# Old cache blocks of seven of sixteen attention groups go through a DRAM copy made during the expert blocks

### Which function is being tuned?

```python
# layer 1: 32 experts, 4 of them for each token; layer 2, attention:
q = rope(rms(x @ Wq)); k = rope(rms(x @ Wk)); v = x @ Wv    # 8 query heads, 4 key heads, 32 wide
pos = kv_lens[:, None] + arange(T)
blk = take_along_axis(block_tables, pos // 16, axis=1)
k_blocks = k_blocks.at[blk, :, pos % 16, :].set(k)           # new tokens are written into the cache
v_blocks = v_blocks.at[blk, :, pos % 16, :].set(v)
k_all, v_all = k_blocks[block_tables], v_blocks[block_tables]
allowed = (kpos <= pos) & (kpos > pos - 128)                 # window of 128 tokens
p = softmax(where(allowed, q @ k_all.T * SCALE, -inf))
out = (p @ v_all) @ Wo
```

### What was edited?

Groups 3, 5, 7, 9, 11, 13 and 15 are now "copied". In the block loop GpSimd gathers their old rows, 22 at a time, into `yT`, and SyncE stores 44 rows at a time from there into the new DRAM tensor `win_d`. In attention a copied group gathers its changed rows into window slot 3 and scatters them over their places in `win_d`; SyncE then loads the turned layout straight from `win_d` with two transfers. The other nine groups share slots 0 to 2. The index of an old row that is changed anyway is now out of bounds, so that no gather moves it; VectorE works out these indices and the places in `win_d` in four more instructions. The turn of group 0 is issued by the queues of SyncE and ScalarE, four transfers each. ScalarE waits for the last copy before it writes the queries into `yT` (`qT`).

```diff
 QKLINKS = 5
+COPIED = list(range(3, NT, 2))
+TURNED_ROWS = [g for g in range(NT) if g not in COPIED]
 MAGIC = 1.5 * 2 ** 23
...
         sent_d = nc.dram_tensor("sent_d", (SPARE1 + P, ROWW), F32).ap()
+        win_d = nc.dram_tensor("win_d", (len(COPIED) * BPT * WK, 2 * KW), F32).ap()
         back_d = nc.dram_tensor("back_d", (PAIRS, D), F32).ap()
...
         new_i = sb("new_i", [BPT * WB, NT], I32)
+        HALF_WIN = BPT * WB // 2
+        win2_i = sb("win2_i", [HALF_WIN, NT], I32)
+        pat_i = sb("pat_i", [BPT * WB, len(COPIED)], I32)
         tok_i = sb("tok_i", [P, NT], I32)
...
+        def slot(g):
+            return 3 if g in COPIED else TURNED_ROWS.index(g) % 3
+
+        def nth(g):
+            return COPIED.index(g) if g in COPIED else TURNED_ROWS.index(g) // 3
+
         def turned(g):
-            return loaded(g % TPC) + TURNED * (g // TPC + (1 if g % TPC else 0))
+            return loaded(slot(g)) + (32 * (nth(g) + 1) if g in COPIED else TURNED * (nth(g) + (1 if slot(g) else 0)))
+
+        def got_old(g):
+            return 16 * (TPC + (2 * len(COPIED) if g in COPIED else 0) + nth(g) + 1)
         def got_new(g):
-            return landed(g % TPC) + 16 * (g // TPC + 1) + LATER * (g // TPC if g % TPC else max(g // TPC - 1, 0))
+            before = 0 if g in COPIED else LATER * (nth(g) if slot(g) else max(nth(g) - 1, 0))
+            return landed(slot(g)) + 16 * (nth(g) + 1) + before
         def turned_later(g):
-            return landed(g % TPC) + 16 * (g // TPC + 1) + LATER * (g // TPC + (1 if g % TPC else 0))
+            return landed(slot(g)) + 16 * (nth(g) + 1) + LATER * (nth(g) + (1 if slot(g) else 0))
+
+        def copied_in(i):
+            return 16 * (TPC + i + 1)
+
+        def copied_out(n):
+            return 32 + 16 * (n + 1)
+
+        COPY_IN_AT = {4 + 5 * i: i for i in range(2 * len(COPIED))}
+        COPY_OUT_AT = {4 + 21 + 2 * 5 * n: n for n in range(len(COPIED))}
+        LAST = [max(g for g in range(NT) if slot(g) == j) for j in range(4)]
+        win_rows = win_d.rearrange("(r o) n -> r (o n)", o=BLOCK)
+        win_keys = win_d.rearrange("(m q x) n -> m x q n", q=BPT, x=WK)
+
+        def bounce(n, r0, r1):
+            p0 = n % 2 * 64
+            return yT[:, :, :].rearrange("p k n -> p (k n)")[p0 + r0:p0 + r1, :]
         L1.into0, L1.gone0 = [-16 * len(range(j, FIRSTS, AHEAD)) for j in range(AHEAD)], [0] * ORING
-        L3.into0 = [turned(NT - TPC + j) for j in range(AHEAD)]
-        L3.gone0 = [turned_later(NT - TPC + j) for j in range(ORING)]
+        L3.into0 = [turned(g) for g in LAST]
+        L3.gone0 = [got_new(g) if g in COPIED else turned_later(g) for g in LAST]
         gu3 = a["gu3"].rearrange("p (g k n) -> p g k n", g=2, k=KD)
...
         def window(g):
-            return (g % 2) * 64, (g // 2) % 2
+            return slot(g) % 2 * 64, slot(g) // 2
...
                 sp.dma_start(tok_i[:, :], tok_d.rearrange("(i b) t -> (b t) i", b=BPT)).then_inc(s["tokld"], 16)
+            sp.dma_start(win2_i[:, :], win_i[HALF_WIN:2 * HALF_WIN, :]).then_inc(s["tokld"], 16)
...
             for b in range(FIRSTS, NBK):
+                if b in COPY_OUT_AT:
+                    n = COPY_OUT_AT[b]
+                    sp.wait_ge(s["gold3"], copied_in(2 * n + 1))
+                    if n >= 1:
+                        sp.wait_ge(s["tabld"], copied_out(n - 1))
+                    sp.dma_start(win_rows[n * BPT * WB:(n + 1) * BPT * WB, :], bounce(n, 0, BPT * WB)).then_inc(s["tabld"], 16)
                 sp_block(sp, L1, b)
...
             for g in range(NT):
-                t = g % TPC
+                t = slot(g)
                 sp.wait_ge(s["gone%d" % t], got_new(g))
...
                     sp.wait_ge(s["o_ps"], O_CREDIT + BPT * (g - KV2 + 1))
+                if g in COPIED:
+                    if g > COPIED[0]:
+                        sp.wait_ge(s["into3"], turned(g - 2))
+                    for h, (x0, x1) in enumerate(((0, 96), (96, WK))):
+                        sp.dma_start(kv2[g % KV2][0:x1 - x0, h, :, :], win_keys[nth(g)][x0:x1, :, :])\
+                            .then_inc(s["into3"], 16)
+                    continue
                 if g == 0:
                     for q, name in enumerate(FIRST):
-                        for h in range(2):
-                            sp.dma_start(*rows_of(g, h, q)).then_inc(s[name], 16)
+                        sp.dma_start(*rows_of(0, 0, q)).then_inc(s[name], 16)
                     continue
...
                 pool_block(pool, L1, b)
+                if b in COPY_IN_AT:
+                    i = COPY_IN_AT[b]
+                    n, r0 = i // 2, i % 2 * HALF_WIN
+                    if i >= 1:
+                        pool.wait_ge(s["gold3"], copied_in(i - 1))
+                    if i % 2 == 0 and n >= 2:
+                        pool.wait_ge(s["tabld"], copied_out(n - 2))
+                    if i == 0:
+                        pool.wait_ge(s["tokld"], 48)
+                    index = (win_i, win2_i)[i % 2]
+                    gather(bounce(n, r0, r0 + HALF_WIN), a["cache"], index[0:HALF_WIN, COPIED[n]:COPIED[n] + 1], s["gold3"],
+                           bounds_check=NROWS - 1, oob_is_err=False)
...
                 gather((early, big)[half][p0:p0 + BPT * WB, 0:ROW], a["cache"], win_i[0:BPT * WB, g:g + 1],
-                       s["gold%d" % (g % TPC)])
+                       s["gold%d" % slot(g)], bounds_check=NROWS - 1, oob_is_err=False)
+
+            def changed_rows(g):
+                p0, half = window(g)
+                if g > COPIED[0]:
+                    pool.wait_ge(s["gone3"], got_new(g - 2))
+                gather((early, big)[half][p0:p0 + BPT * WB, 0:ROW], newblk, new_i[0:BPT * WB, g:g + 1], s["gold3"],
+                       bounds_check=SEGS - 1, oob_is_err=False)
+
+            def put_changed(g):
+                p0, half = window(g)
+                pool.wait_ge(s["gold3"], got_old(g))
+                nc.gpsimd.indirect_dma_start(
+                    out=win_rows, out_offset=bass.IndirectOffsetOnAxis(ap=pat_i[0:BPT * WB, nth(g):nth(g) + 1], axis=0),
+                    in_=(early, big)[half][p0:p0 + BPT * WB, 0:ROW], in_offset=None,
+                    bounds_check=len(COPIED) * BPT * WB - 1, oob_is_err=False).then_inc(s["gone3"], 16)
             def new_rows(g):
-                t = g % TPC
+                t = slot(g)
                 p0, half = window(g)
-                pool.wait_ge(s["gold%d" % t], 16 * (TPC + g // TPC + 1))
+                pool.wait_ge(s["gold%d" % t], got_old(g))
                 gather((early, big)[half][p0:p0 + BPT * WB, 0:ROW], newblk, new_i[0:BPT * WB, g:g + 1], s["gone%d" % t],
...
             def turn_rows(g):
-                t = g % TPC
+                t = slot(g)
                 pool.wait_ge(s["gone%d" % t], got_new(g))
...
             pool.wait_ge(s["segst"], 32)
-            pool.wait_ge(s["tokld"], 32)
+            pool.wait_ge(s["tokld"], 48)
             for c in range(NCH):
...
                     old_rows(2)
-                    old_rows(3)
             pool.wait_ge(s["scattered"], 16 * NT)
-            for g in range(TPC):
+            pool.wait_ge(s["tabld"], copied_out(len(COPIED) - 1))
+            for g in range(3):
                 new_rows(g)
+            changed_rows(3)
             pool.wait_ge(s["qkv_end"], 1)
...
             pool.wait_ge(s["fint_sb"], 2)
-            for g in range(1, TPC):
-                turn_rows(g)
+            turn_rows(1)
+            turn_rows(2)
+            put_changed(3)
             def next_rows(g):
-                t = g % TPC
-                if g == TPC:
+                before = TURNED_ROWS[TURNED_ROWS.index(g) - 3]
+                if before == 0:
                     for name in FIRST:
...
                 else:
-                    pool.wait_ge(s["into%d" % t], turned(g - TPC))
-                    pool.wait_ge(s["gone%d" % t], turned_later(g - TPC))
+                    pool.wait_ge(s["into%d" % slot(g)], turned(before))
+                    pool.wait_ge(s["gone%d" % slot(g)], turned_later(before))
                 old_rows(g)
-            next_rows(TPC)
-            next_rows(TPC + 1)
-            for g in range(TPC, NT):
-                new_rows(g)
-                if g > TPC:
-                    turn_rows(g - 1)
+            next_rows(4)
+            next_rows(6)
+            new_rows(4)
+            for g in range(4, NT, 2):
+                changed_rows(g + 1)
+                turn_rows(g)
                 if g + 2 < NT:
-                    next_rows(g + 2)
-            turn_rows(NT - 1)
+                    new_rows(g + 2)
+                if g + 4 < NT:
+                    next_rows(g + 4)
+                put_changed(g + 1)
...
             def queries_out(c):
+                if c == 0:
+                    act.wait_ge(s["tabld"], copied_out(len(COPIED) - 1))
                 act.wait_ge(s["qps_ready"], c + 1)
...
```

(18 more changed lines are left out.)

### Where does the old version spend its time?

One profiled execution on the slowest core, in us unless ns is written; L12 is line 12 of the kernel. 1 busy time (PEld: TensorE's weight loads), 2 busy tenths in 40 slices (PEclk: granted clock), 3 DMA queues, 4 the chain that ended last, 5 costly groups with the idle time before them and its releaser, 6 DMA issues.

```text
span 1055.8 us, 17313 instructions
## 1 busy us (share of the span) xinstructions
PE 860.9 (82%) x5173; PEld 669.7 (63%) x5173; DVE 569.6 (54%) x1669; ACT 363.4 (34%) x1001; POOL 386.8 (37%) x411
## 2 busy tenths in 40 slices
PE   2999998812899995785267787998998989999976
PEld 1787786612788884653256566877646657777765
DVE  5647886550677765277046666954353444443322
ACT  3435242420344442112146566841153232222210
POOL 7200626375566665553523342200047103433000
PEclk9999999965999998988569888996998999999998
DMA  9143205598545552852568788600142203332131
GB/s 345 34 160 80 72 22 182 199 250 229 165 144 154 154 155 91 251 197 68 112 143 166 157 174 166 163 2 1 54 152 107 81 10 90 101 99 85 37 100 60
DMA packets 67243, 132.24 MB, mean 125 GB/s; under 512 B 19652, under 2 KB 48733, under 8 KB 64163
## 3 DMA queue, kind: packets, MB, share of 16 engines
q1 hardware_dynamic: 45747, 74.75, 23.9%
q0 software_dynamic: 20960, 54.53, 19.3%
q10 hardware_dynamic: 448, 1.86, 0.7%
HBM read 87.39 MB, written 43.30 MB: 124 GB/s over the span
## 4 chain that ended last, share of the span: by engine, by line
PE 30%; DMA 9%; DVE 6%; issue 3%; ACT 2%; SPq 1%; POOL 1%; DVEq 0%; POOLq 0%; ACTq 0%
PE ps L458 9%; PE ps L736 5%; PE ps L754 3%; DMA big<-newblk,new_i 2%; DMA big<-big 2%; PE ps L2403 2%; PE ps L2358 1%; PE ps L2255 1%; PE ps L2297 1%; DMA big<-early 1%; SPq L987 1%; DMA early<-in_cache,win_i 1%; DMA early<-big 1%; DMA big<-in_cache,win_i 1%; DVE work L1834 1%
## 5 line engine op out<-in xcount | busy, mean ns | idle before, releaser
L820 POOL DMA_INDIRECT sent_d<-mid,slot_i x88 | 98.7, 1122 | 114.7 <-DVE mid L619 68.8
L811 POOL DMA_INDIRECT back_d<-early,mid x95 | 94.7, 996 | 59.2 <-issue 43.6
L754 PE MATMUL ps<-early 96*128 (+1 forms) x346 | 98.1, 384 | 0.0
L492 DVE TENSOR_TENSOR hidl<-work,hidh 128x512 fp32r<-128x512 f32 (+1 forms) x56 | 38.8, 693 | 99.3 <-ACT hidh L485 99.3
L765 ACT ACTIVATE early<-ps 128x256 f32<-128x256 f32 x134 | 51.4, 384 | 112.0 <-PE ps L726 111.2
L736 PE MATMUL ps<-big,early 128*128 x380 | 88.3, 356 | 0.9 <-ACT early L765 0.4
L782 DVE TENSOR_TENSOR early<-early,ps 128x96 f32<-128x96 f32 (+1 forms) x134 | 37.2, 278 | 93.8 <-ACT early L770 72.6
L498 ACT ACTIVATE work<-ps 128x512 f32<-128x512 f32 (+1 forms) x56 | 33.4, 596 | 146.2 <-PE ps L458 146.1
L811 POOL DMA_INDIRECT back_d<-big,mid x39 | 38.4, 984 | 110.5 <-DVE big L795 106.3
L726 PE MATMUL ps<-late,mid 128*128 128x128 f32 x268 | 53.3, 281 | 23.9 <-DMA mid<-sent_d,first_i 21.6
L736 PEld LDWEIGHTS ps<-big,early 128*128 128x128 f32 x380 | 61.6, 195 | 9.4 <-issue 4.1
(11 more groups left out here) (398 smaller groups left out, 2097.1 us busy)
## 6 DMA issues: line engine op xcount, KB each, us to landing
mid<-sent_d SPq DMA_DIRECT2D x124, 130.0 KB
big<-back_d SPq DMA_DIRECT2D x16, 512.0 KB
early<-back_d SPq DMA_DIRECT2D x16, 256.0 KB, 3.2
early<-in_w SPq DMA_DIRECT2D x3, 1024.0 KB, 14.0
big<-in_gate SPq DMA_DIRECT2D x1, 3072.0 KB, 11.6
big<-in_up SPq DMA_DIRECT2D x1, 3072.0 KB, 11.4
early<-in_gu SPq DMA_DIRECT2D x1, 2816.0 KB, 10.6
sent_d<-work SPq DMA_DIRECT2D x19, 130.0 KB, 3.8
```

What stands on the lines that cost most here:

```text
L492: nc.vector.tensor_tensor(low[0:w, slot, :], silu[0:w, slot, :], high[slot][0:w, :], ALU.subtract).then_inc(s["hid_ready"], 1)
L754: last = nc.tensor.matmul(ps[:, 6 + j % 2, 0:D], L.hTb[j % 2][0:f1 - f0, h * P:(h + 1) * P], L.down[0:f1 - f0, h, bass.ds(owners[j] * D, D ...
L811: nc.gpsimd.indirect_dma_start(out=back_d, out_offset=bass.IndirectOffsetOnAxis(ap=xblk[b % XRING][:, D:D + 1].bitcast(I32), axis=0), in_= ...
L820: nc.gpsimd.indirect_dma_start(out=sent_d, out_offset=bass.IndirectOffsetOnAxis(ap=L.slot_i[:, i:i + 1], axis=0), in_=L.rows[c][:, t, n, : ...
```

### How long did it take before?

| | us |
|---|---|
| median of 3 runs | 1054.35 (1048.8 to 1061.82) |
| the profiled execution | 1057.58, span 1055.8 |
| TensorE busy | 860.9 (82%) |
| VectorE busy | 569.6 (54%) |
| GpSimd busy | 386.8 (37%) |
| ScalarE busy | 363.4 (34%) |
| software DMA queue (GpSimd's) | 20960 packets, 54.53 MB, 19.3% of 16 engines |
| main hardware DMA queue (SyncE's) | 45747 packets, 74.75 MB, 23.9% |

### Did it help?

Slower: a run takes 0.85% more time than it did.

| | before | after |
|---|---|---|
| median of 42 runs each | 1056.76 us | 1065.9 us |
| ratio after to before | | 1.0085, 95% interval 1.0069 to 1.01 |
| span of the profiled execution | 1055.8 us | 1061.2 us |
| block loop, first to last issue of a block write | 148.1 us (265.7 to 413.8) | 179.1 us (261.9 to 441.0) |
| last write of new keys issued | 497.9 us | 527.8 us |

A forecast was written before the change was run, and what follows sets the result against it. TensorE was taken to bound the block loop and row transfers attention; 30 us gained in attention less 5 in the earlier stages gave 1054 - 25 = 1029 us, range 1008 to 1050.

The forecast's parts named there:

- the price of the added transfers in the block loop: Block loop: 14 gathers and seven copies fit; 4 us for late block loads, about 1 us for VectorE's four added instructions.
- The free DMA share: Block loop: DMA engines at 0.53 over a 50 us stretch in which TensorE is busy throughout, so the added transfers fit.
- the first keys: Start of attention: first keys come about 6 us earlier, since two queues issue four transfers each.
- a gather of changed rows and a put into the DRAM copy alternating: Attention, copied groups on one slot: a pair takes 9 us gather, 7 put, 2 issues: 18 us, against 13.6 computing.
- the five rounds from group 5 to group 15: Attention: from group 5's put at about 545 us, five 18 us rounds are 90 us, to group 15's at about 635.
- 30 us for the stage: Attention: ends near 663 us instead of 693, which gives 30 us.
- The way to the other side: Put 15 us, pair 26 us (40 more over five rounds), loop loses 10 instead of 5; kernel at about 1074 us.
- a put of 15 us: Attention, in the strongest case against the forecast: the put into DRAM takes 15 us instead of 7.
- More than 2% slower: Whole kernel: the slower outcome, chance 0.07, beside 0.57 for faster by over 2% and 0.36 for within 2%.

### Why was the prediction wrong?

The forecast was 1029 us, 25 us faster: 30 us won in attention and 5 us lost before it. Measured were 1065.9 against 1056.76 us.

**The step that failed is the price of the added transfers in the block loop.** The prediction saw TensorE at 50 of 50 us, GpSimd at 32 and the DMA engines at a share of 0.53, concluded that 14 gathers and seven copies fit there, and charged 4 us for late block loads. The loop grew by 31 us, from 148.1 to 179.1. This is the main cause of the outcome: with the attention part alone, and neither gathers nor copies in the loop, the kernel took 1027.7 us, 38.2 us less than the whole change. The spans of the two profiled executions differ by 34.3 us (1061.2 and 1026.9); the loop is 30.2 us longer (179.1 and 148.9), and its last write comes 27.2 us later.

**Why it cost so much: half of it hangs on the four block loads and four block writes that the loop keeps in flight.** At one block each 1.5 us a transfer has about 6 us to land. With nothing added, and eight in flight, the block writes landed in 2.1 to 3.5 us. Beside the first copy a block load took 8.0 us and a block write 7.9, and TensorE stopped, though over 100 us of the loop the DMA engines were busy for only 0.61 of the time. The free DMA share, on which the price rested, says nothing of that limit. With eight loads and eight writes in flight, and the same gathers and copies, the kernel took 1041.4 us and the loop 154.0. Loads and writes were deepened together, so which of the two rings matters more was not told apart.

**The other half stays open.** With eight in flight and nothing added the kernel took 1022.1 us, so the added gathers and copies still cost 19.3 us, 9.7 of them in the loop. What the traces do show is a second delay that deeper rings don't remove: ahead of the gate and up matmuls of each block TensorE loads the expert's number from a table in SBUF, and its weight loads stood 13.7 us there with eight in flight, 15.2 with four, and 2.9 in the kernel before. That the rest of the cost comes from this was not tested.

**What did not help.** Giving the copies to another engine's queue (1066.6 us), cutting them into four smaller ones spread over the loop (1068.7 us) or into 2 KB pieces (1067.6 us) left the kernel where it was (1065.9 us). The four smaller ones shortened the waits for landings, but one load of the expert's number then took up to 2.2 us (0.55 us at most in the kernel before), so that run is no clean test of size.

**Gathers and copies.** Without the copies the kernel took 1042.0 us; with copies and no gathers 1050.0, against 1027.7 with neither; so the gathers cost 14.3 and the copies 22.3 us. Gathers cut to one row each, same issue and waits, left the loop at 149.5 us (148.9 with neither), so GpSimd's issue time, 1.28 us for each write or gather, is not what costs.

**A term that was not in the sum.** After a stop of some 3 us TensorE was granted half its clock for the next 4 us and 0.66 for the 4 us after: four matmuls took 1.64 us instead of 0.91. Over 100 us of the loop the mean fell from 0.99 to 0.93. It makes each stop dearer, but with the copies cut in four the clock was 0.96 and the kernel no faster.

**Attention: right in mechanism and size, but for the first keys.** The prediction had a gather of changed rows and a put into the DRAM copy alternating at 18 us for two groups; measured are 18.7 in the middle of the stage, and 91.3 us for the five rounds from group 5 to group 15 with the attention part alone (forecast 90). It had the first group's keys complete 6 us earlier, from two queues that issue four transfers each. Counted from the last write of new keys they were complete after 32.2 us before, 29.7 with the attention part alone and 32.2 with the whole change. It had 30 us for the stage; the attention part alone took 28.8 us off the kernel (1056.5 to 1027.7 us), and in its trace the output projection's long run starts at 666.5 us instead of 697.0. With the whole change it started at 701.4 us, as the stage began 30 us later (last write of new keys at 527.8 instead of 497.9 us) and was 25.5 us shorter (173.6 instead of 199.1 us from that write to the long run).

**The way to the other side** was named, late loads in the loop, but priced at 10 us, and it came with a put of 15 us that did not occur: the puts in the chain took 5.9 to 9.6 us. More than 2% slower, which had a chance of 0.07, did not come either; the measured 0.9% lies within the 2% that had 0.36. The range's upper end of 1050 was too low, as it rested on the 5 us for the loop.

### What carries over to other kernels?

Before moving transfers into a stage that seems to have DMA time to spare, compute the time that its own transfers may take: buffers in flight times the pace (here 4 x 1.5 us). Compare it with their landing time beside the added transfers (here 8 us), and not with that of the quiet stage (2.1 to 3.5 us) or with the DMA share. If the first is the shorter, try deeper rings before another queue or smaller pieces, which gained nothing here; and keep a control with deep rings and nothing added, as it shows what depth does not buy back (here 19.3 of 38.2 us). When a change has a part that wins and a part that pays for it, run the winning part alone with harmless data: it shows the most there is to gain (28.8 us here) before the payment is tuned.

### What did the runs show of the hardware that was not expected?

- The DMA engines stood at a share of 0.61 and 174 GB/s while TensorE waited for them, and reached 0.73 and 208 GB/s with eight loads and writes in flight instead of four and the same gathers and copies.
- After 4 us in which TensorE was busy for only 1.30, the next 4 us had a granted clock of 0.50.
- TensorE's load of one number from a table in SBUF into a register took 0.30 to 0.31 us in the median in all kernels here, but at the most 0.55 us in the kernel before, 0.95 with the whole change and 2.21 with the copies cut in four. SyncE's, ahead of each block load, took at the most 0.67, 0.94 and 3.11 us in the same three.
- Every kernel with gathers in the loop needed 85.8 to 86.8 us from the loop's last write to the last write of new keys (86.7 with one-row gathers), and those without 82.8 to 84.1. These 3 us are in none of the waits read here, and their cause stays open.
